# Half blocks behind the experts' second layer, in a fused graph-convolution and mixture-of-experts kernel

## The edit

Behind the second layer the unit becomes two tiles (a half block). Each half gets a bank of its own out of three (the third, `ps_s`, held the gate's results until block 2), its own signal from TensorE, its own bias addition, finish and signal to GpSimd. ScalarE normalises the rows of blocks from 5 on; VectorE only prepares minus mean times reciprocal deviation (`shift`). In block n + 1, ScalarE multiplies the last two tiles of block n between the evacuations of the hidden layer. Low parts move behind the finish; block 2's biases stand between the two halves of block 1's finish, and the last low part inside a finish. GpSimd drains after blocks 7 and 14 and no longer after block 10. In the last group's step one product of layer E moves from before to behind the gate's transposes.

```diff
+        def y_place(n, h):
+            at = halves_before(n) + h
+            if n < 2:
+                return ps_y[n], 2 * h * P
+            return (ps_s, *ps_y)[(at - halves_before(2)) % 3], 0
...
-                pool.wait_ge(res_set, n + 1)
-                for t in range(TILES[n]):
...
+                for h in halves(n):
+                    pool.wait_ge(res_set, halves_before(n) + h + 1)
+                    for t in range(2 * h, 2 * h + 2):
...
-                if n == 10:
+                if n in (7, 14):
                     nc.gpsimd.drain()
...
+            def norm(n):                       # ScalarE
+                r = taken[n % RING]
+                act.wait_ge(shift_set, n - HEADS)
+                act.wait_ge(xt_done, n)
+                for t in range(TILES[n]):
+                    op = nc.scalar.activation(xe[:, t, :], r[:, t, 0:D], ACT.Identity,
+                                              bias=r[:, t, ROW_MEAN:ROW_MEAN + 1], scale=r[:, t, ROW_RSTD:ROW_RSTD + 1])
+                op.then_inc(xe_set, 1)
+
+            def times_prob(n, t):
+                if t % 2 == 0:
+                    act.wait_ge(y_read, halves_before(n) + t // 2 + 1)
...
-            def hidden(n, piece):
+            def hidden(n, piece, scaled=()):
...
+                    if k < len(scaled):
+                        times_prob(n - 1, scaled[k])
...
             for n in range(2, NB):             # ScalarE
+                late = range(0 if n == 3 else TILES[n - 1] - 2, TILES[n - 1])
                 for piece in range(len(BLOCKS[n])):
-                    hidden(n, piece)
+                    hidden(n, piece, late if n > 2 and piece == 0 else ())
                 if n + 1 < NB:
                     xe_high(n + 1)
-                times_prob(n - 1)
-            times_prob(NB - 1)
+                if n == 2:
+                    for t in range(TILES[1]):
+                        times_prob(1, t)
+                if HEADS < n + 2 < NB:
+                    norm(n + 2)
+                if n > 2:
+                    for t in range(TILES[n] - 2):
+                        times_prob(n, t)
+            for t in range(2):
+                times_prob(NB - 1, t)
...
+            def shift(n):                      # VectorE
+                r = taken[n % RING]
+                dve.wait_ge(taken_in[n % RING], loads_of(n))
+                t = slice(0, TILES[n])
+                v.scalar_tensor_tensor(r[:, t, ROW_MEAN], r[:, t, ROW_MEAN], -1.0, r[:, t, ROW_RSTD],
+                                       ALU.mult, ALU.mult).then_inc(shift_set, 1)
...
             for n in range(2, NB):             # VectorE
-                if n + 1 < NB:
+                if n == 2:
                     xe_low(n + 1)
-                if n + 2 < NB and n + 2 != HEADS:
-                    norm(n + 2)
-                finish(n - 1)
-                add_bias(n)
+                for h in halves(n - 1):
+                    finish(n - 1, h, (lambda: xe_low(n + 1)) if n == NB - 2 and h == 1 else None)
+                    if n == 2 and h == 0:
+                        for half in halves(n):
+                            add_bias(n, half)
+                if HEADS < n + 2 < NB:
+                    shift(n + 2)
+                if 2 < n < NB - 2:
+                    xe_low(n + 1)
+                if n > 2:
+                    for h in halves(n):
+                        add_bias(n, h)
                 if n + 2 == HEADS:
                     norm(n + 2)
-            finish(NB - 1)
+            for h in halves(NB - 1):
+                finish(NB - 1, h)
...
+            def experts_out(n, half):          # TensorE
+                at = halves_before(n) + half - halves_before(2)
+                if at == 0:
+                    pe.wait_ge(slot_set, NG)
+                if at > 0:
+                    pe.wait_ge(y_read, halves_before(at) if at < 3 else at + halves_before(2) - 2)
+                bank, col = y_place(n, half)
...
                 if last:
-                    layer_e(i, range(2))
+                    layer_e(i, range(1))
                     gate_t(i - 1, last)
-                    layer_e(i, range(2, 3))
+                    layer_e(i, range(1, 3))
```

More of the change, by code:

```diff
@@ L212, in adj_gnn_moe_kernel @@
         w1_h_set, w1_l_set = sem("w1_h_set"), sem("w1_l_set")
-        xe_set, xt_done, xe_h_set, xe_l_set = sem("xe_set"), sem("xt_done"), sem("xe_h_set"), sem("xe_l_set")
+        shift_set, xe_set, xt_done, xe_h_set, xe_l_set = sem("shift_set"), sem("xe_set"), sem("xt_done"), sem("xe_h_set"), sem("xe_l_set")
         hid_done, hid_set = sem("hid_done"), sem("hid_set")
-        y_done, y_read, y_set, res_set = sem("y_done"), [sem(f"y_read{i}") for i in range(2)], sem("y_set"), sem("res_set")
+        y_done, y_read, y_set, res_set = sem("y_done"), sem("y_read"), sem("y_set"), sem("res_set")
         y_cut_set, y_inf_set, y_fixed = sem("y_cut_set"), sem("y_inf_set"), sem("y_fixed")
@@ L231, in results_before, with halves, halves_before @@
             return 16 * sum(TILES[m] for m in range(n % YR, n, YR))
+        def halves(n):
+            return range(TILES[n] // 2)
+        def halves_before(n):
+            return sum(len(halves(m)) for m in range(n))
+        def y_place(n, h):
[3 more added lines that the diff above has]
+            return (ps_s, *ps_y)[(at - halves_before(2)) % 3], 0
         def spans(n):
@@ L325, in _ @@
                 if n >= RING:
-                    sp.wait_ge(res_set, n + 1 - RING)
+                    sp.wait_ge(res_set, halves_before(n + 1 - RING))
                 load_taken(n)
@@ L410, in results @@
                     pool.wait_ge(x1_out[1], 16 * NG // 2)
-                pool.wait_ge(res_set, n + 1)
-                for t in range(TILES[n]):
[L413 to L416, removed]
+                for h in halves(n):
+                    pool.wait_ge(res_set, halves_before(n) + h + 1)
+                    for t in range(2 * h, 2 * h + 2):
+                        nc.gpsimd.indirect_dma_start(
+                            out=out_rows, out_offset=bass.IndirectOffsetOnAxis(res_row[n % YR][:, t:t + 1], 0),
+                            in_=y[n % YR][:, t, :], in_offset=None,
+                            bounds_check=T - 1, oob_is_err=False).then_inc(res_out[n % YR], 16)
             for n in range(NB):
                 results(n)
-                if n == 10:
+                if n in (7, 14):
                     nc.gpsimd.drain()
@@ L498, in xe_high @@
                 high(xe_h[:, 0:c], ps_t[:, 0:c], xe_h_set)
-            def hidden(n, piece):
+            def norm(n):
[9 more added lines that the diff above has]
+                    act.wait_ge(y_read, halves_before(n) + t // 2 + 1)
+                op = nc.scalar.activation(y[n % YR][:, t, :], y_bias[n % 2][:, t, :], ACT.Copy,
+                                          scale=taken[n % RING][:, t, ROW_PROB:ROW_PROB + 1])
+                if t % 2:
+                    op.then_inc(y_set, 1)
+            def hidden(n, piece, scaled=()):
                 e, _, at, nt = list(spans(n))[piece]
@@ L559, in _ @@
             xe_high(2)
-            times_prob(0)
+            for t in range(TILES[0]):
+                times_prob(0, t)
             for n in range(2, NB):
+                late = range(0 if n == 3 else TILES[n - 1] - 2, TILES[n - 1])
                 for piece in range(len(BLOCKS[n])):
-                    hidden(n, piece)
+                    hidden(n, piece, late if n > 2 and piece == 0 else ())
                 if n + 1 < NB:
                     xe_high(n + 1)
-                times_prob(n - 1)
-            times_prob(NB - 1)
+                if n == 2:
[8 more added lines that the diff above has]
+                times_prob(NB - 1, t)
         @block.vector
@@ L781, in xe_low, with add_bias @@
                 low(xe_l[:, 0:c], ps_t[:, 0:c], xe_h[:, 0:c], xe_l_set)
-            def add_bias(n):
-                if n == 0:
+            def shift(n):
[4 more added lines that the diff above has]
+                                       ALU.mult, ALU.mult).then_inc(shift_set, 1)
+            def add_bias(n, h):
+                if n == 0 and h == 0:
@@ L786, in add_bias @@
                     dve.wait_ge(w2_come, 16 * (E + 1))
-                if n >= YR:
+                if n >= YR and h == 0:
                     dve.wait_ge(res_out[n % YR], results_before(n))
[L790 to L801, removed]
+                dve.wait_ge(y_done, halves_before(n) + (h + 1 if n > 1 else len(halves(n))))
+                e, = [e for e, _, at, nt in spans(n) if at <= 2 * h < at + nt]
+                bank, col = y_place(n, h)
+                ps = bank[:, col:col + 2 * P].rearrange("p (t d) -> p t d", t=2)
+                bias = b2_sb[:, e, :].unsqueeze(1).to_broadcast([P, 2, D])
@@ L802, in finish @@
+                v.tensor_tensor(y_bias[n % 2][:, 2 * h:2 * h + 2, :], ps, bias, ALU.add).then_inc(y_read, 1)
+            def finish(n, h, between=None):
```

(51 more changed lines are left out.)

## What the kernel has to compute

```python
def slconv(x, adj, W):                       # adj * adj: S is adj
    return einsum('nm,bmh->bnh', adj * adj, einsum('bnf,fh->bnh', x, W))
h = layernorm(x)
h = relu(slconv(h, adj, W1)); h = relu(slconv(h, adj, W2))
x = x + slconv(h, adj, W3)

t = layernorm(x).reshape(T, D)
probs = softmax(t @ gate_w + gate_b)
idx = argmax(probs); prb = probs[idx]        # one expert for each row
pos = place of the row in its expert's queue; kept = pos < C      # C = 1280
buf[idx, pos] = t
hmid = relu(einsum('ecd,edf->ecf', buf, w1) + b1)
ybuf = einsum('ecf,efd->ecd', hmid, w2) + b2
y = nan_to_num(ybuf[idx, pos] * prb * kept, nan=0, posinf=1e4, neginf=-1e4)
out = x + y
```

## Baseline

| what | value |
|---|---|
| time, median of 3 runs | 408.46 us (408.09 to 410.43) |
| the profiled execution: its own time, its span | 408.34 us, 406.6 us |
| busy share of the span: TensorE, VectorE, ScalarE, GpSimd | 95%, 79%, 52%, 47% |
| second layer of two neighbouring blocks begins on TensorE (timeline) | 284.82 and 291.61 us |
| multiplying one tile by its probability on ScalarE (80 times) | 396 ns each |
| normalising one tile on VectorE (48 times between 300 and 390 us) | 369 ns each |
| issue of one result's indirect DMA on GpSimd (80 times) | 1140 ns each |

### Profiler output for the unedited kernel

How to read it: one execution, slowest core, us unless ns; L and a number is a source line. 1 busy time by engine, 2 the same in 40 slices (tenths; PEclk the granted TensorE clock), 3 DMA queues, 4 the chain that set the end, 5 groups by cost and what they waited for, 6 DMA issues and landing times. The chain is left out here.

```text
span 406.6 us, 7395 instructions
## 1 busy us (share of the span) xinstructions
PE 386.2 (95%) x2596; PEld 345.9 (85%) x2596; DVE 323.2 (79%) x1083; ACT 212.8 (52%) x424; POOL 191.6 (47%) x191
## 2 busy tenths in 40 slices
PE   7999999999999999999999999999999999999930
PEld 6888888888888888888888878998989898989930
DVE  5689888988988988988987777786877877786770
ACT  3544544644644644544544435556666666666630
POOL 2211542442442442452451440457787565487774
PEclk9999999999999999999999999999999999999995
DMA  7970254333333323311301206105312132311000
GB/s 220 343 251 27 83 165 118 102 102 112 112 91 111 114 88 112 104 42 57 98 11 53 66 14 158 36 10 149 93 47 65 32 80 60 81 46 53 4 21 32
DMA packets 50196, 36.23 MB, mean 89 GB/s; under 512 B 4644, under 2 KB 44554, under 8 KB 50160
## 3 DMA queue, kind: packets, MB, share of 16 engines
q1 hardware_dynamic: 39216, 25.98, 21.7%
q0 software_dynamic: 4608, 6.64, 5.1%
q10 hardware_dynamic: 6336, 3.15, 2.7%
HBM read 19.52 MB, written 19.17 MB: 95 GB/s over the span
## 5 line engine op out<-in xcount | busy, mean ns | idle before, releaser
L413 POOL DMA_INDIRECT out<-y,res_row x80 | 91.2, 1140 | 36.7 <-issue 28.7
L373 POOL DMA_INDIRECT slots<-row,slot_no x64 | 64.8, 1013 | 74.8 <-DVE slot_no L726 56.4
L505 ACT ACTIVATE hid<-bank,b_t 128x512 f32<-128x512 f32 (+1 forms) x100 | 56.8, 607 | 44.1 <-PE bank L896 43.7
L1072 PE MATMUL bank<-w_sb,hid 128*128 128x128 f32 x640 | 75.3, 275 | 0.0
L1072 PEld LDWEIGHTS bank<-w_sb,hid 128*128 128x128 f32 x640 | 73.3, 192 | 0.0
L462 ACT ACTIVATE h_h<-bank 128x512 fp32r<-128x512 f32 x64 | 38.3, 598 | 57.2 <-PE bank L896 57.2
L892 PE MATMUL bank<-ah_h,gw_h 128*128 128x512 f32 x128 | 53.1, 415 | 0.3 <-DVE h_l L633 0.3
L346 POOL TENSOR_TENSOR rstd<-ve,minus_half 128x4 f32<-128x4 f32 x16 | 16.5, 1033 | 77.3 <-DVE ve L602 77.3
L896 PE MATMUL bank<-ah_l,gw_h 128*128 128x512 f32 x128 | 50.4, 394 | 0.0
L893 PE MATMUL bank<-ah_h,gw_l 128*128 128x512 f32 x128 | 50.3, 393 | 0.0
L633 DVE SCALAR_TENSOR_TENSOR h_l<-bank,h_h 128x512 fp32r<-128x512 f32 x64 | 43.7, 683 | 2.7 <-ACT h_h L462 2.2
(11 more groups left out here) (120 smaller groups left out, 834.9 us busy)
## 6 DMA issues: line engine op xcount, KB each, us to landing
slots<-no_row SPq DMA_DIRECT2D x4, 1320.0 KB, 8.6
row<-in_x SPq DMA_DIRECT2D x16, 256.0 KB, 3.0
out<-row SPq DMA_DIRECT2D x16, 256.0 KB, 3.3
taken<-slots SPq DMA_DIRECT2D x15, 264.0 KB, 3.0
xin<-in_x ACTq DMA_DIRECT2D x12, 256.0 KB, 3.0
w_in<-in_L_ffn_w SPq DMA_DIRECT2D x8, 256.0 KB, 4.4
w_sb<-in_L_ffn_w SPq DMA_DIRECT2D x8, 256.0 KB, 4.7
taken<-slots SPq DMA_DIRECT2D x10, 132.0 KB, 3.1
```

Of the source, the lines that this page charges most:

```text
L373: nc.gpsimd.indirect_dma_start(out=slots, out_offset=bass.IndirectOffsetOnAxis(slot_no[g % 2][:, j:j + 1], 0), in_=row[g % 2][:, j, :], in ...
L413: nc.gpsimd.indirect_dma_start(out=out_rows, out_offset=bass.IndirectOffsetOnAxis(res_row[n % YR][:, t:t + 1], 0), in_=y[n % YR][:, t, :], ...
L505: nc.scalar.activation(hid[:, k, cols], ps_h[k][:, cols], ACT.Relu, bias=b1_t[:, e * FC + k:e * FC + k + 1]).then_inc(hid_set, 1)
L1072: op = mm(ps_y[n % 2][:, t * P:(t + 1) * P], hid[:, k, t * P:(t + 1) * P], w2_sb[:, e, k, :], start=k == 0 and t == 0, stop=k == FC - 1 an ...
```

## On the chip

Change in run time: -1.2%.

The changed kernel takes 403.92 us (median of 4 runs, 403.62 to 404.25), against 408.42 us for the kernel before (408.09 to 410.43): a ratio of 0.988, with a 95% interval of 0.9847 to 0.9913. The profiled execution took 404.17 us, with a span of 402.3 us.

The account below looks back on a forecast made before the run. TensorE was taken to bound the stage, with the gain behind its end: last VectorE result at about 394.8 us, two issues to 397.3, 4.5 us less than 401.80, giving 404.0 us, range 402.0 to 407.0.

Parts of the forecast that it names:

- where the gain lies: Behind TensorE's end, the last 16.4 us: a block's last half finished about 3 us sooner, its first half 6 us sooner.
- The rival, that TensorE waits 0.6 us in each of 15 blocks: ScalarE, nearly full, or the later low part makes TensorE wait, ending at about 413 us; slower had chance 0.08.
- which wait ends last: At the end, the wait for the last VectorE result and two issues, to 397.3 us, outlasts GpSimd's queue, through at 396.1.
- the last 20 issues: GpSimd's issues left after the drain behind block 14: 25.8 us, from about 370.3 to 396.1 us.
- the end of the drain after block 14: In GpSimd's queue: block 14 out at about 361.5 us, then two issues and the drain, ending at about 370.3 us.
- TensorE should again finish at 390.18 us: End of TensorE's last second layer: unmoved at 390.18 us, since the change adds no matmul.
- the last VectorE result at 394.8 us: End of VectorE's last half, 1.84 us from cut to sum, its bias behind block 19's finish: about 394.8 us.
- 4.8 us behind the last issue: End of the program: the span ends 4.8 us after GpSimd's last issue, as seen before the change.
- VectorE's balance: VectorE's work per block: halves cost about 0.9 us more, the moved normalisation gives back over 1 us.

## Review

### Why the prediction was right, and which terms of it were off

**The main cause.** The kernel's end is GpSimd's: it must issue 80 indirect DMAs, about 1.3 us each, and before the change a block's four became ready together and late, so that twelve issues stood in a row behind the end of block 17 at 384.96 us and took from 385.76 to 401.80 us. With halves GpSimd has the blocks up to 17 issued before the first half of block 18 is finished at 387.60 us, although TensorE runs 1.9 us later there; only eight issues stand in the last row, from 388.40 to 398.82 us. The program then ends 3.48 in place of 4.80 us later, because the last drain stands after block 14 and not after block 10. The halves with the old drain took 405.30 us (3.8 us less by the ratio of 0.9908), the drains alone 407.26 us (1.7 us by 0.9958); both together gave 4.5 us. The two parts add up to more than the whole by 1 us, which is within what executions of one kernel differ by.

**Right: where the gain lies.** The prediction put the whole gain behind TensorE's end, in a GpSimd that catches up before the last blocks. It said that a block's last half would be finished about 3 us sooner and its first about 6 us sooner; measured from the start of block 17's second layer, they came after 8.22 and 5.96 us in place of 11.75 us for the whole block, 3.5 and 5.8 us sooner. The rival, that TensorE waits 0.6 us in each of 15 blocks and the kernel takes 413 us, didn't come: from block 5's second layer to block 18's TensorE took 88.27 us, against 88.19 us before.

**Right by a tie: which wait ends last.** The prediction let the last VectorE result and two issues set the end, with GpSimd's queue through at 396.1 us. The last two issues do follow that result, but GpSimd had just come free: without waiting it would have begun them at 396.45 us, and it began them at 396.58. The row of eight issues behind block 18's first half, which the prediction didn't name, ends as late, within 0.3 us of waiting. It took the last 20 issues at 25.8 us without a wait; they took 29.4 us (369.42 to 398.82), 3.45 us of which GpSimd waited for results of blocks 16 to 20.

**Right by luck: the end of the drain after block 14.** It was forecast at 370.3 us (361.5 us, two issues, and the old drain's 6.09 us); the next issue was at 369.42 us. But block 14's last issue ended at 366.27 us, 2.2 us later than that sum has it, and the drain took 3.15 us, 2.9 us less.

**Off: "TensorE should again finish at 390.18 us".** It finished at 392.56 us. Some 0.75 us of this is there before block 2, mostly from the start of the execution. The change itself cost 1.11 us between blocks 2 and 18: a wait of 0.53 us for block 4's low part, which now stands behind a finish on VectorE, and a second layer of block 4 that took 4.19 in place of 3.74 us, in which the weight loads waited for ScalarE's hidden layer (0.25 us). Another 0.52 us are in block 20's second layer (2.47 in place of 1.95 us), where ScalarE's multiplications stand between the evacuations. All four profiled kernels with the halves from the second layer on show the first 1.1 to 1.4 us (110.63 to 110.88 us from block 2 to 18 in place of 109.52).

**Off: the last VectorE result at 394.8 us.** It came at 395.78 us, as late as before the change. TensorE's end was 2.38 us later than the prediction had it; from there to the last result it took 3.2 us, where the prediction allowed 4.6 us and the kernel before took 5.7. Two issues were then priced at 2.5 us; from the result to the end of the second it was 3.04 us, since GpSimd begins only 0.8 us after a result that it waits for. Together the last issue was 1.5 us later than forecast (398.82 for 397.3). Even with the last result at 394.8 us and all else as it was, it would have come only some 0.1 us sooner, because of the row of eight.

**Off: 4.8 us behind the last issue, taken as fixed.** It was 3.48 us, and this made good nearly all of the 1.5 us: 397.3 + 4.8 = 402.1 us was forecast for the span, 398.8 + 3.5 = 402.3 us came. The time of 404.0 us was met within 0.1 us by luck, by two errors that cancel. The prediction saw the drains only as stops inside GpSimd's queue, all at one price. What a drain and the end cost goes by the indirect DMAs since the last drain: 64, 52 and 28 of them cost 6.09, 5.11 and 3.15 us, which is 0.082 us each, and the end of the program with 20 in place of 36 is 1.32 us shorter, 0.082 us each again. Moving the drain alone, in the old kernel, took the same 1.32 us off the end.

**Right in the sum, without weight: VectorE's balance.** The prediction set 0.9 us a block for the halves against over 1 us that the moved normalisation gives back. VectorE was busy 6.85 of 10 us in place of 7.29. But with the normalisation put back on VectorE the kernel took 404.02 us, at 8.63 of 10 us busy: VectorE had the room, and this part of the change moved nothing that the runs can tell (ratios of 0.9877 and 0.988).

**What stays open.** With the new drains and only finish and issue in halves the kernel took 405.30 us, so the rest of the change brings between 1.4 us (by the medians, from different chips) and 2.5 us (by the profiled tails, 24.27 to 20.64 us, less the 1.1 us that TensorE loses). Executions of one kernel differ by 0.3 to 2.6 us, and these runs don't settle it closer. That rest holds halves further up the chain and a new order of ScalarE's and VectorE's work; which of the two brings it was not tried.

### What to carry to other kernels

When one engine issues at a fixed price per item and ends last, look at when its items become ready, not at how busy the engine ahead of it is: handing them over in halves shortened the end although both TensorE and VectorE had more to wait or to do. Count what a drain, and the end of the program, still has to clear, and put the last drain as late as the queue can afford. Read a tail from a fixed point of the work and not from the start of the run, because the starts differ by as much as the terms that are being weighed.

### What the runs showed of the hardware

GpSimd's drain and the end of the program took time by the number of indirect DMAs since the last drain, 0.082 us for each, over about 0.9 us for the drain (with the 0.30 us that stand between two issues anyway). This rests on five profiled numbers from kernels of two orders of work and came out the same in each: 6.09, 5.11 and 3.15 us for drains behind 64, 52 and 28 DMAs, and 4.80 and 3.48 us from the last issue to the end with 36 and 20 left. The time since the last drain fits them less well: by the differences between 64 and 52, 52 and 28, and 36 and 20 DMAs it comes to 0.048, 0.026 and 0.054 us a microsecond (an estimate, with the drain ahead of these taken to start at about 205 us). Why a drain costs this is not shown, and whether it is the DMAs or their descriptors that count can't be told, since all are of 128 rows.

An issue of GpSimd could be held up by VectorE's long instructions. In the kernel before, five issues between 280 and 370 us took 2.3 us instead of 0.97, and each ended with the predicated copy of a whole block; two of them (timeline of GpSimd and VectorE):

```profile
287.27 2.35 POOL L413 DMA_INDIRECT out<-y,res_row  x1 [0.30 <-issue]
...
288.89 0.75 DVE L811 COPY_PREDICATED y<-y_bad,y_inf 128x512 f32<-128x512 uint32 x1
...
294.07 2.34 POOL L413 DMA_INDIRECT out<-y,res_row  x1 [0.30 <-issue]
...
295.68 0.75 DVE L811 COPY_PREDICATED y<-y_bad,y_inf 128x512 f32<-128x512 uint32 x1
```

The issues end at 289.62 and 296.41 us, the copies at 289.64 and 296.43 us; the other three end 0.02 us ahead of their copy too. With finishes of half a block no issue between 300 and 400 us took over 1.23 us, and the mean over all fell from 1140 to 1019 ns. The Trainium skill, in "GPSIMD Engine Reference", section Specifications, says that GpSimd shares its SBUF interfaces with VectorE and that there is contention with VectorE's instructions in a two-port performance mode or with two SBUF inputs. The trace agrees in the times of these ends, for a copy with two SBUF inputs; no run took the contention away by itself.
